# A graph layer with sorted and gathered edges: sixteen superblocks sorted and nine gathered, src sorted ahead of dst, marks in pairs of fp16 columns

## The edit

Nine superblocks are gathered and sixteen sorted, so there are 15 middle phases. The first two steps of a phase have no gathered group (15 groups in phase 0, 14 in each middle phase, none in the last), there are seven slots, and the weighed marks have seven too, where they had four. In the prologue src is loaded in two parts, the sorted one first; the sort runs right after the layer norm's variance, the work on dst after the low digits are made. GpSimd makes the table of h in fp16, where ScalarE and VectorE did. The digits are stored in 8 bits. The marks of a group are made from fp16 pairs: ScalarE copies five rows of marks twice over into fp16, and VectorE compares them, two columns together, with an fp16 row of numbers.

```diff
-GATHERED = 10
-SORTED = 15
+GATHERED = 9
+SORTED = 16
-RP = 8
-RH = 4
+RP = 7
+FIRST = 2
+PER_STEPS = STEPS - FIRST
...
             sp.dma_start(x_sb, x.rearrange("(p i) f -> p i f", p=C)).then_inc(x_in, 16)
-            sp.dma_start(src_i.rearrange("p (u e) -> p u e", e=P), src.rearrange("(u p e) -> p u e", p=C, e=P)).then_inc(src_in, 16)
+            sp.dma_start(src_place[:, GATHERED:, :], src_tiles[:, GATHERED:, :]).then_inc(src_in, 16)
+            sp.dma_start(src_place[:, 0:GATHERED, :], src_tiles[:, 0:GATHERED, :]).then_inc(rest_in, 16)
...
             with pool.Fori(0, end) as ps:
                 pool.wait_ge(pass_open, ps + 1)
+                pool.wait_ge(h_back, ps * 16 + 16)
                 pool.sem_inc(begun_pool, 1)
+                nc.gpsimd.tensor_copy(table[:, 0].rearrange("p k f -> p (k f)"), h_rows).then_inc(top_done, 1)
+                pool.wait_ge(top_done, ps + 1)
+                pool.sem_inc(begun_pool, 1)
+                nc.gpsimd.tensor_tensor(table[:, 1].rearrange("p k f -> p (k f)"), h_rows,
+                                        table[:, 0].rearrange("p k f -> p (k f)"), ALU.subtract).then_inc(table_done, 1)
...
+                def rel_of_p(q, x):
+                    nc.scalar.copy(rel_p[:, slot_of(x)], rel_t[:, bass.ds(q * J, J)].unsqueeze(2).to_broadcast([P, J, 2])).then_inc(rel_p_in, 1)
+                def rel_of_s(u, g):
+                    nc.scalar.copy(rel_s[:, g % RS], rel_t[:, bass.ds(u * LISTS + (QT + g * J), J)].unsqueeze(2).to_broadcast([P, J, 2])
+                                   ).then_inc(rel_s_in, 1)
...
-                def find_hits(hit, tile):
-                    return nc.vector.tensor_tensor(hit, iota[:, 0:WINDOW].unsqueeze(1).to_broadcast([P, J, WINDOW]),
-                                                   rel_t[:, bass.ds(tile, J)].unsqueeze(2).to_broadcast([P, J, WINDOW]), ALU.is_equal)
+                def find_hits(hit, rel):
+                    return nc.vector.tensor_tensor(hit.rearrange("p j (w i) -> p j w i", i=2),
+                                                   edge_no[:, 0:WINDOW].rearrange("p (w i) -> p w i", i=2).unsqueeze(1).to_broadcast([P, J, WINDOW // 2, 2]),
+                                                   rel.unsqueeze(2).to_broadcast([P, J, WINDOW // 2, 2]), ALU.is_equal)
...
-                        sum_p((t + 1) * STEPS + step, t * 2 + 2 + step // RP, step)
+                        if step >= FIRST:
+                            q = STEPS - FIRST + 1 + step - FIRST
+                            sum_p(t * PER_STEPS + q, t * (PER_STEPS // RP) + q // RP, step)
...
-                    if step < REST:
-                        sum_p(SORTED * STEPS + step, SORTED * 2 + step // RP, step)
```

More of the change, by code:

```diff
@@ L44 @@
 ROUNDS_SRC = 12
+ZERO = 64
 def start_of(j):
@@ L63, with slot_of, place_p @@
 RS = 5
-RP = 8
-RH = 4
+RP = 7
+FIRST = 2
+PER_STEPS = STEPS - FIRST
 SUMS = [[]] + [list(range(25 * (x - 1) // 15, 25 * x // 15)) for x in range(1, STEPS)]
-REST = GATHERED * GROUPS - SORTED * STEPS
-PER_PHASE = STEPS + GROUPS
+PER_PHASE = PER_STEPS + GROUPS
+assert PER_STEPS % RP == 0
+def slot_of(x):
+    return (x - FIRST + 1) % RP
 def step_of(g):
     return [y for y in range(STEPS) if g in SUMS[y]][0]
-def place_p(x, last):
-    return min(x, REST if last else x) + sum(len(SUMS[y]) for y in range(x))
+def place_p(x):
+    return x - FIRST + sum(len(SUMS[y]) for y in range(x))
 def place_s(g, last):
-    x = step_of(g)
-    return min(x + 1, REST if last else x + 1) + g
+    return (0 if last else max(0, step_of(g) - FIRST + 1)) + g
 def bass_gnn_preln(
@@ L110, in bass_gnn_preln @@
     assert E == C * CHUNK and TILES == (GATHERED + SORTED) * LISTS and N == C * NP
-    assert N <= NPAD <= N + WINDOW and REST > 0
+    assert N <= NPAD <= N + WINDOW and NQ == SORTED * PER_STEPS + 1
     h_ext = nc.dram_tensor("h_ext", (2 * NPAD, H), F32, kind="Internal").ap()
@@ L162, in bass_gnn_preln @@
         src_f = big[0:C, 0:CHUNK]
-        dst_f = big[0:C, CHUNK:2 * CHUNK]
-        wgt_f = big[0:C, 2 * CHUNK:3 * CHUNK]
+        wgt_f = big[0:C, CHUNK:2 * CHUNK]
+        dst_f = big[0:C, 2 * CHUNK:3 * CHUNK]
         src_i = src_f.bitcast(I32)
@@ L190, in bass_gnn_preln @@
         sq = mid[0:C, 2 * NP * H:3 * NP * H].rearrange("p (i f) -> p i f", f=H)
+        temp = mid[0:C, 0:SORTED * P].rearrange("p (u j) -> p u j", j=P)
+        span_row = mid[0:1, RS * J * FS:RS * J * FS + 2 * NG].rearrange("p (k g) -> p k g", k=2)
         vals_p = sb("vals_p", [P, RP, J, F])
[L193 to L194 removed]
+        sel_p = sb("sel_p", [P, RP, J, WINDOW])
+        hit_p = sb("hit_p", [P, RP, J, WINDOW], F16)
         perm_raw = sb("perm", [P, RS * P * J // 2])
@@ L207, in bass_gnn_preln @@
         edge_no = sb("edge_no", [P, P], F16)
+        rel_s = sb("rel_s", [P, RS, J, 2], F16)
+        rel_p = sb("rel_p", [P, RP, J, 2], F16)
         own_i = sb("own_i", [P, NA], I32)
@@ L238, in bass_gnn_preln @@
         src_in = sem("src_in")
+        rest_in = sem("rest_in")
+        rows_made = sem("rows_made")
+        digits_made = sem("digits_made")
         dst_in = sem("dst_in")
@@ L288, in bass_gnn_preln @@
         h_in = [sem(f"h_in{s}") for s in range(RP)]
+        rel_s_in = sem("rel_s_in")
+        rel_p_in = sem("rel_p_in")
         hit_s_in = sem("hit_s_in")
@@ L317, in bass_gnn_preln @@
         FIRST_LOW = FIRST_POS + len(rank_parts)
-        TURNS = FIRST_LOW + len(rank_parts)
+        FIRST_REL = FIRST_LOW + len(rank_parts)
+        TURNS = FIRST_REL + len(tile_parts)
         HALF_F = H // 2
@@ L340, in edge_of, with groups_of, loads_of @@
             return edge_h[(x + 1) % 2][:, n * HP:(n + 1) * HP]
+        def groups_of(slot):
+            return -(-(NQ - slot) // RP)
+        def loads_of(slot):
+            return groups_of(slot) + 1
         def passes_on(eng):
@@ L391, in _ @@
                     load_p(q, q)
+                sp.wait_ge(digits_made, 2)
                 for g in range(RS):
@@ L420, in _ @@
                         low_ahead(0, step, 1)
-                    sums_p(step, step)
+                    if step >= FIRST - 1:
+                        sums_p(step - 1, step)
                 with sp.Fori(0, SORTED - 1) as t:
@@ L443, in _ @@
             loops = passes_on(sp)
-            ahead = [sp.snap(loops * (SORTED * BLOCKS // 2 * 16) + n) for n in (32, 16)]
-            sp.wait_ge(low_in[0], ahead[0])
+            ahead = sp.snap(loops * (SORTED * BLOCKS // 2 * 16) + 16)
+            sp.wait_ge(low_in[0], ahead)
             sp.sem_inc(begun_sp, 1)
-            sp.wait_ge(low_in[1], ahead[1])
+            sp.wait_ge(low_in[1], ahead)
             sp.sem_inc(begun_sp, 1)
+            for slot in range(RP):
+                loads = sp.snap(loops * (loads_of(slot) * 16))
+                sp.wait_ge(ea_p[slot], loads)
+                sp.sem_inc(begun_sp, 1)
             stored = 0
@@ L538, in _ @@
                                     ).then_inc(low_in[b], 16)
-            act.wait_ge(hot_in, 1)
-            nc.scalar.dma_start(low_all[:, 0, :], low_dram[:, 2 * COLS * LISTS:2 * COLS * LISTS + HOT].to_broadcast([P, HOT])
-                                ).then_inc(low_in[0], 16)
+            act.wait_ge(span_out, 16)
+            nc.scalar.dma_start(span_row, base_dram.rearrange("(o k) g -> o k g", o=1)).then_inc(span_in, 16)
+            rel_by_chunk = rel_t[:].rearrange("p (c k) -> p k c", c=C)
+            for i, (k, m) in enumerate(tile_parts):
+                place(FIRST_REL + i, rel_by_chunk[:, k:k + m, :], m)
             act.wait_ge(h_stored, 16)
@@ L573, in _ @@
                 act.wait_ge(pass_open, ps + 1)
[L574 to L577, removed]
+                rel_of_p(0, FIRST - 1)
+                rel_of_p(1, FIRST)
+                sel_of_p(0, FIRST - 1)
                 for step in range(STEPS):
-                    sel_of_p(step + 2, step + 2)
+                    if step + 3 < STEPS:
+                        rel_of_p(step + 2, step + 3)
+                    else:
+                        for g in SUMS[step + 3 - STEPS]:
+                            rel_of_s(0, g)
+                    if step + 2 < STEPS:
+                        sel_of_p(step + 1, step + 2)
                     if step + 2 >= STEPS:
@@ L587, in _ @@
                             place_h(t, g)
-                        sel_of_p((t + 1) * STEPS + (step + 2), step + 2)
+                        if step == 0:
+                            rel_of_p(t * PER_STEPS + (STEPS - FIRST + 1), FIRST)
+                        if step + 3 < STEPS:
+                            rel_of_p(t * PER_STEPS + (STEPS - FIRST + 2 + step), step + 3)
+                        for g in SUMS[(step + 3) % STEPS]:
+                            rel_of_s(t if step + 3 < STEPS else t + 1, g)
+                        if step + 2 < STEPS:
+                            sel_of_p(t * PER_STEPS + (STEPS - FIRST + 1 + step), step + 2)
                         for g in groups_ahead(step):
@@ L592, in _ @@
```

(105 more changed lines are left out.)

138 lines of the change are left out of this document (43 added, 95 removed).

## The program it belongs to

```python
h = jnp.maximum(_layernorm(x, axis=-1), 0.0)                 # 12500 nodes x 16
hn = h @ W_node.T                                            # W_node 16 x 16
rf = edge_attr_64 @ W_review.T                               # 400000 edges x 64 -> 16
m = (hn[src] + rf) * edge_weight1
out = x + jax.ops.segment_sum(m, dst, num_segments=12500)    # dst is sorted, src is random
```

## The kernel as it stood

| | us |
|---|---|
| profiled execution, its own time | 1,900.56 |
| its span in the trace | 1,898.7 |
| prologue, to the first look-up | 159 |
| phase 0 | 70 |
| 14 middle phases, each | 111 |
| last phase, sums only | 98 |
| product with the weights and output | 18 |
| busy in the span: PE | 1,561.5 |
| busy: DVE | 1,482.6 |
| busy: POOL | 1,376.2 |
| busy: ACT | 898.2 |
| share of the chain that ended last: POOL | 52% |
| PE | 17% |

### Profiler output for the unedited kernel

The page is one execution under the profiler, slowest core; times in us unless marked ns, Lnnn a source line. Parts: engine busy times, 40 slices in busy tenths (PEclk is TensorE's granted clock), DMA queues, the critical chain, the costliest instruction groups (busy, mean ns, idle before and its releaser), DMA issues.

```text
span 1898.7 us, 72158 instructions
## 1 busy us (share of the span) xinstructions
PE 1561.5 (82%) x23874; PEld 1534.5 (81%) x23874; DVE 1482.6 (78%) x3239; ACT 898.2 (47%) x3561; POOL 1376.2 (72%) x1300
## 2 busy tenths in 40 slices
PE   0116989898989989898998999898999989989666
PEld 0116888898989989898988989897998989989654
DVE  5996987797878779697978778787878778788543
ACT  1212354454546445454645545454455545455442
POOL 2634777777777777777777777777777777777770
PEclk9657999898989989899999989899899989999755
DMA  3503454454545435454544444445445444444622
GB/s 119 100 4 100 97 118 96 94 125 91 127 98 118 111 82 122 91 128 98 118 112 107 107 98 110 103 112 117 101 96 122 97 100 115 114 104 98 100 40 42
DMA packets 512156, 191.30 MB, mean 101 GB/s; under 512 B 472234, under 2 KB 495359, under 8 KB 511479
## 3 DMA queue, kind: packets, MB, share of 16 engines
q1 hardware_dynamic: 469361, 173.64, 38.3%
q0 software_dynamic: 40000, 10.32, 5.6%
q10 hardware_dynamic: 2368, 2.02, 0.4%
HBM read 182.96 MB, written 2.89 MB: 98 GB/s over the span
## 4 chain that ended last, share of the span: by engine, by line
POOL 52%; PE 17%; issue 15%; DVE 7%; DMA 5%; ACT 1%; POOLq 1%; DVEq 0%; ACTq 0%; SPq 0%
POOL vals_p L492 52%; PE found L1021 8%; PE seg L1056 5%; DMA vals_p<-h_ext,idx_t 3%; PE seg L1047 2%; DMA big<-in_dst_dram 2%; PE edge_h L1035 1%; DVE by_rank L658 1%; DVE big L658 1%; DVE big L659 1%; DVE by_rank L659 1%; ACT mid L551 1%; PE found L1029 0%; DMA low_dram<-by_rank 0%; PE found L1111 0%
## 5 line engine op out<-in xcount | busy, mean ns | idle before, releaser
L492 POOL DMA_INDIRECT vals_p<-h_ext,idx_t x1250 | 1363.0, 1090 | 469.2 <-issue 375.1
L1021 PE MATMUL found<-table,big 128*128 128x128 f16 (+4 forms) x15360 | 844.4, 219 | 59.5 <-DVE by_rank L810 33.4
L1021 PEld LDWEIGHTS found<-table,big 128*128 128x128 f16 x15360 | 824.5, 103 | 63.9 <-issue 63.8
L551 ACT ACTIVATE sel_p<-hit_p,wgt_t 128x64 f32<-128x64 f16 x1250 | 325.5, 335 | 770.9 <-DVE hit_p L770 763.8
L551 ACT ACTIVATE mid<-mid,wgt_t 128x64 f32<-128x64 f16 x1875 | 468.5, 333 | 22.0 <-DVE mid L770 20.4
L1056 PE MATMUL seg<-mid 128*96 128x64 f32 x3750 | 402.1, 267 | 15.7 <-ACT mid L564 15.0
L1056 PEld LDWEIGHTS seg<-mid 128*96 128x96 f32 x3750 | 382.0, 183 | 17.1 <-issue 16.2
L707 DVE TENSOR_SCALAR big<-low_all,own 128x2004 f16<-128x2004 f16 x484 | 339.4, 743 | 12.3 <-DMA low_all<-low_dram 12.3
L1047 PE MATMUL seg<-sel_p,vals_p 128*80 128x64 f32 x2500 | 243.2, 249 | 115.7 <-DMA vals_p<-h_ext,idx_t 115.5
L1047 PEld LDWEIGHTS seg<-sel_p,vals_p 128*80 128x80 f32 x2500 | 219.2, 164 | 126.7 <-issue 82.3
L801 DVE SCALAR_TENSOR_TENSOR acc<-seg,count_s,acc 96x64 f32 x375 | 105.2, 280 | 128.2 <-issue 87.8
(11 more groups left out here) (128 smaller groups left out, 381.8 us busy)
## 6 DMA issues: line engine op xcount, KB each, us to landing
low_all<-low_dram SPq DMA_DIRECT2D x120, 501.0 KB
mid<-in_edge_attr_dram SPq DMA_DIRECT2D x375, 160.0 KB
vals_p<-in_edge_attr_dram SPq DMA_DIRECT2D x250, 160.0 KB
vals_p<-h_ext,idx_t POOLq DMA_INDIRECT x1250
big<-in_src_dram SPq DMA_DIRECT2D x1, 1562.5 KB
big<-in_dst_dram SPq DMA_DIRECT2D x1, 1562.5 KB
big<-in_edge_weight_dram SPq DMA_DIRECT2D x1, 1562.5 KB
h_ext<-mid SPq DMA_DIRECT2D x2, 781.2 KB
```

What stands on the lines that cost most here:

```text
L492: pool.indirect_dma_start(vals_p[:, q % RP, j, R:F], None, h_ext, bass.IndirectOffsetOnAxis(ap=idx_t[:, q * J + j:q * J + j + 1], axis=0), ...
L551: last = nc.scalar.activation(sel[:, j, :], hit[:, j, :], ACT.Copy, scale=wgt_t[:, bass.ds(tile + j, 1)])
L1021: last = nc.tensor.matmul(found[x % 2][:, r * P:r * P + n], hot[:, x // 2 % 2, a, col:col + P], rows, start=(a == 0 and part == 0), stop=( ...
```

## Timing with the edit

The edit saved 4.4% of the run time.

The kernel after takes 1,810.28 us (median of 4 runs, 1,796.52 to 1,820.24), the kernel before 1,892.2 us (4 runs, 1,889.18 to 1,898.55): a ratio of 0.9559, 95% interval 0.9516 to 0.9603, so 4.4% faster. The forecast was 1,843 us (1,808 to 1,885). The profiled execution took 1,820.24 us, with a span of 1,818.5 us, 80.2 us under the 1,898.7 us of before.

The account below looks back on a forecast made before the run. GpSimd's gathers were taken to bound the middle phases, with TensorE close behind and limiting after the change. Savings of 3 (main stage) + 28 (last phase) + 17 (prologue) = 48 us gave 1,843 us, range 1,808 to 1,885 us.

Parts of the forecast that it names:

- GpSimd set the middle phase: Middle phases before the change: GpSimd's 80 gathers at 1.38 us each take 110 us, the whole of a 111 us phase.
- TensorE sets the end at 103.4 us a phase: Middle phases after: 70 gathers take 97 us, so TensorE limits; 15 x 103.4 against 14 x 111 us gives almost nothing.
- 5.8 us of waits for gathers: Middle phase: TensorE's waits for gathered rows, 69.1 us over twelve phases, taken off the 111 us.
- 1.9 us for two sums: Middle phase: two gathered sums fewer on TensorE, some 0.97 us each, taken off the 111 us.
- The last phase is paced by its gathers: Last phase: 98 us, paced by 50 gathers (69 us); with none it was estimated at 70 us, 28 us less.
- The prologue gives 17 us: Prologue: 13 us of dst work moves into VectorE's 12 us idle time and the sort starts earlier; 17 us less.
- the sixteenth superblock: Prologue: sorting sixteen superblocks for fifteen was to give back 4 to 5 us.
- The marks in pairs bring nothing: VectorE's marks: shortened from 482 to perhaps 310 ns, but VectorE is not the limit.
- The other side: Middle phases stay at 109 us through coupled engines or longer gathers: 81 us more, about 1,924 us; chance of slower 0.09.

## Review

### Why the prediction was right, and where it was not

**The main cause.** The time fell by 82 us (80 us in the traces) because the middle phases no longer wait for GpSimd's gathers (24 us in all, with one phase more to run), because the last phase lost its gathered groups and was put in a better order (39 us), and because the prologue became shorter (18 us), above all by sorting before it works on dst. For the middle phases one run shows it alone: with nothing changed in the old kernel but every fifth gather left out, a phase fell from 110.9 to 101.8 us, the 101.9 of the changed kernel.

**GpSimd set the middle phase: right.** The forecast took 1.38 us a gather and 80 gathers as the whole of 111 us. A gather measured 1.37 us after the change, 70 of them take 96 us, and GpSimd now waits for TensorE (49 us in twelve phases, 3 before). The Trainium skill, "DMA: Bandwidth & Descriptors", section "SWDGE vs HWDGE vs iDMA", says that software on GpSimd computes the descriptors of each DMA issued there; the trace agrees in so far as each gather occupies GpSimd for 0.94 us or more, with 0.30 us between two.

**TensorE sets the end at 103.4 us a phase: right engine, mis-sized by 1.5 us.** The forecast took off 5.8 us of waits for gathers and 1.9 us for two sums. A phase took 101.9 us. The waits for gathers went, as forecast. But other waits grew from 4.4 to 7.2 us a phase, and TensorE's own work became 4.2 us shorter than counted, as the granted clock rose from 0.93 to 0.97. The forecast priced a wait at its own length; it also costs the matmuls that follow at the half level (ten matmuls took 1.56 us for 0.90 behind one 3.94 us wait), here up to 4.1 us a phase, by the stretches at the half level that begin at such waits. With every fifth gather left out of the old kernel and all sums kept, TensorE's busy time fell by 4.5 us a phase, of which the clock explains about 3.3 (106 us of twelve phases at the half level for 185). The 1.9 us for two sums, on the other hand, was nearly all given back: TensorE's waits for ScalarE's placing rose from 8.8 to 30.2 us in twelve phases, 1.8 us a phase, and that kernel with every fifth gather left out, which makes all 16 gathered sums, needs no more for a phase (101.8 us) than the changed one with 14. That the placing is waited for because no gathered sum stands before it in a phase's first two steps is likely, but no run tests it. Fifteen times 1.5 us is 23 of the 33 us by which the time came out lower; but two more traces of these middle phases (the new kernel with only its prologue or only its last phase put back) gave 101.4 and 100.6 us, so the size is good to about 1 us a phase. The Trainium skill, "TensorE: Matmul & The Clock Gate", section "HAM oscillation — how this bites in real kernels", tells of a matmul kernel whose waits for a DMA throttle the array, so that the work behind them starts slow; the trace agrees, with the 1.56 us for 0.90.

**The last phase is paced by its gathers: wrong.** The forecast gave it 28 us, with the pace of 50 gathers as the reason; it gave 39, mostly for other reasons. Only 40 of the 50 gathers fell into that phase, and the last was over 35 us before its end. Leaving the ten groups' gathers out of the old kernel took only 9.6 us off (101.2 to 91.6). Putting the old order of VectorE's and ScalarE's work back into the new kernel cost 18.2 us (62.3 to 80.5). The other 11 us, from 91.6 to 80.5, are what is left between these two kernels; no run takes it apart, but the ten gathered sums, 15.3 us of TensorE at the half level, are the likely cause. The order was in the full diff, and the forecast passed over it: it took the waits for gathers (21.9 us of TensorE's in that phase) for all that held it. With the gathers gone and the old order kept, TensorE's waits for ScalarE's placing of the same step's rows rose from 6.2 to 16.5 us and took most of their place; in the new order they are 1.7 us. That 28 us came so near owes something to luck: with the old order kept the phase would have given 21 us (101.2 to 80.5).

**The prologue gives 17 us: right in size (18.1), with larger parts.** With dst put back ahead of the sort the first look-up came 21.2 us later, 10.3 us of it a wait for dst to land that nothing hid. Against this the sort itself grew from 64.6 to 71.2 us: 2.5 us for the sixteenth superblock, near to what was forecast for it (4 to 5 us in the whole prologue), and 4.1 us that the forecast did not have, as two steps of 1.22 us took 2.39 and 4.16 us beside GpSimd's making of the table. In the kernel before, the first look-up waited besides for VectorE's half of the table, ready 4 us after the one-hot rows (158.7 and 154.7 us); GpSimd makes it now, and as no run puts that back alone, how the 18 us divide is not shown.

**The marks in pairs bring nothing: right.** Alone in the old kernel they measured a ratio of 0.9989 (0.9971 to 1.0007); taken out of the new one the time was 1,817.62 us for 1,810.28 us, intervals overlapping, though each mark is 0.16 us shorter: nothing that is clear of the noise. With the old marks VectorE was busy for 1,057 us of twelve phases where it was for 980, and the phase was no longer, so VectorE was not its limit. The Trainium skill, "VectorE: DVE Perf Modes", section "Mode 2×_1P — pack two bf16 into one 32-bit read", says that adjacent 16-bit elements are read two at a time; the trace agrees, with 320 elements in 317 ns for 482.

**The other side did not come.** The feared 109 us a phase would have needed gathers that lengthen beside the paired marks (with the marks alone put into the old kernel a gather took 1,078 ns against 1,074) or a TensorE that stays bound to the other engines' steps (7.2 us of waits a phase in all). Its price was also reckoned too low: 15 times the 5.6 us between 103.4 and 109 us is 84 us and not 81, and the time 1,927 us.

### What to carry to other kernels

Price a wait of TensorE by what comes behind it as well: look at the granted clock in windows on both sides of it, and at the same matmul's duration. In a stage where three engines hand work on in turn, look first at what TensorE waits for and in which order the producers issue it; the new order of the last phase (ScalarE's hand-over a step earlier, VectorE's permutations first) was worth 18 us here, once the gathers and their sums were gone, and the gathers that seemed to pace the stage 9.6 us, with the old order kept. What each is worth in the other sequence no run shows. And test a diff's parts alone: of this one's named parts the marks were worth nothing that shows, and one that is not named, the last phase's order, about a fifth of the gain in the traces (18 of 80 us).

### What the hardware showed that was not expected

VectorE's sort steps, 1.22 us each, took 2.39 and 4.16 us beside GpSimd's work on the table. From the timeline of the kernel after (start, duration):

```profile
74.03 1.72 POOL L519 CAST table<-perm 128x1568 f16<-128x1568 f32 x1 [60.20 <-DMA perm<-h_ext]
74.44 2.39 DVE L707 TENSOR_TENSOR by_rank<-big 125x1024 f32<-125x1024 f32 x1
75.94 3.90 POOL L522 TENSOR_TENSOR table<-perm,table 128x1568 f16<-128x1568 f32 x1 [0.19 <-POOL table L519]
76.75 4.16 DVE L708 TENSOR_TENSOR by_rank<-big 125x1024 f32<-125x1024 f32 x1
80.01 1.91 POOL L529 DMA_INDIRECT vals_p<-h_ext,idx_t  x1 [0.17 <-issue]
80.95 1.22 DVE L707 TENSOR_TENSOR big<-by_rank 125x1024 f32<-125x1024 f32 x1
```

Each of the two ends just after GpSimd's instruction beside it (76.83 after 75.75, 80.91 after 79.84 us), about one step's length later, as if it had waited for that to end. The Trainium skill, "SBUF — State Buffer", section "SBUF: two separate sides", says that VectorE and GpSimd take a shared pair of ports as a whole, for an instruction, when VectorE reads two inputs from SBUF and GpSimd reads it too; the rows agree. The same sort steps do not lengthen beside gathers (1.22 us from 80.95 us on).
